# Attention's correction products in 32-row tiles, two heads at a time

### What is the reference?

```python
x = x + attn_a(layernorm(x))     # 16 heads of 16, shared query and key
x = x + ffn(layernorm(x))        # FP4 block quantised, 704 hidden
x = x + attn_b(layernorm(x))     # the stage that is changed
x = x + ffn(layernorm(x))

# attn_b, 16 heads; content of 16 and rotary of 32 per head
kv_c = rms(x @ W_kv) * g_kv;  q_c = x @ W_q
q = concat(q_c @ W_qdec, rope(q_c @ W_qrope))
k = concat(kv_c @ W_kdec, rope(x @ W_krope))
scores = q @ k.T / sqrt(48)               # causal
out = softmax(scores) @ (kv_c @ W_vdec) @ W_o
```

### Which lines change?

The operand `QX` (shared by the four heads, 128 rows with zeros) and the four copies of `KX` (one for each head, 128 rows) become 128-row operands in which head `s` owns rows `32s` to `32s+31`: the odd rows of both hold the content parts, brought by one strided copy each, and the even rows hold ones against the one-hot maxima. The rest product of head `s` uses those 32 rows alone. Steps E go in pairs: both main products, then both rests, into two banks. X steps are placed behind odd E steps only. VectorE's product now writes all 128 rows of `QX`, from the transposed maxima (interleaved with ones) and `REST`, and so waits for the copies itself.

```diff
-        while g < 3 and x < n_x and x * (n_e - E_ALONE - E_LAST) < n_x * (i + 1 - E_ALONE):
+        while i % 2 and g < 3 and x < n_x and x * (n_e - E_ALONE - E_LAST) < n_x * (i + 1 - E_ALONE):
...
-        SEL = sb("SEL", [32, 4])
+        ONE_HOT = sb("ONE_HOT", [P, NT])
+        REST = sb("REST", [P, T], F16)
...
-        KX = sb("KX", [P, G, T], F16)
+        KX = sb("KX", [P, T], F16)
...
-        NM = sb("NM", [P, G, NT])
+        NM = sb("NM", [P, G, 16, 2])
...
-                sp.dma_start(QX[32:96, :], CLQ[:, :]).then_inc(extras_in, 16)
-                for s in range(G):
-                    sp.dma_start(KX[32 + 16 * s:48 + 16 * s, s, :],
-                                 CHK[16 * s:16 * s + 16, :]).then_inc(extras_in, 16)
+                sp.dma_start(REST[1:P:2, :], CLQ[:, :]).then_inc(extras_in, 16)
+                sp.dma_start(KX[1:P:2, :], CHK[:, :]).then_inc(extras_in, 16)
...
-                    free(u)
                     o = ring(u, kind)
+                    if kind != "E" or i % 2 == 0:
+                        free(u)
...
-                        tr(o[0:32, 0:P], NM[:, :, :].rearrange("p s t -> p (s t)"), IDF[:, :]).then_inc(nm_psum, 1)
-                    elif kind == "E":
+                        tr(o[:, 0:P], NM[:, :, :, :].rearrange("p s t e -> p (s t e)"), IDF[:, :]).then_inc(nm_psum, 1)
+                    elif kind == "E" and i % 2 == 0:
...
+                        pair = (s, o), (s + 1, ring(u + 1, kind))
+                        for head, bank in pair:
+                            if head > s:
+                                free(u + 1)
+                            mm(bank[:, 0:q1 - q0], kk[:, head, kt * P:(kt + 1) * P], q[:, head, q0:q1],
+                               start=True, stop=False)
                         if i == 0:
                             pe.wait_ge(mrow_ready, 1)
-                            pe.wait_ge(extras_in, 16 * 5)
-                        mm(o[:, 0:q1 - q0], kk[:, s, kt * P:(kt + 1) * P], q[:, s, q0:q1], start=True, stop=False)
-                        mm(o[:, 0:q1 - q0], KX[:, s, kt * P:(kt + 1) * P], QX[:, q0:q1],
-                           start=False, stop=True).then_inc(e_psum, 1)
-                        if s == G - 1 and n >= 1:
+                            pe.wait_ge(extras_in, 16 * 2)
+                        for head, bank in pair:
+                            rows = slice(32 * head, 32 * head + 32)
+                            mm(bank[:, 0:q1 - q0], KX[rows, kt * P:(kt + 1) * P], QX[rows, q0:q1],
+                               start=False, stop=True, tile_position=(32 * head, 0)).then_inc(e_psum, 1)
+                        if s == G - 2 and n >= 1:
                             values(n - 1)
...
                         dve.wait_ge(nm_psum, 1)
-                        ve.tensor_tensor(QX[0:32, :].rearrange("p (j n) -> p j n", j=NT),
-                                         o[0:32, 0:P].unsqueeze(1).broadcast_to([32, NT, P]),
-                                         DELTA[:, :].unsqueeze(2).broadcast_to([32, NT, P]),
+                        dve.wait_ge(extras_in, 16 * 2)
+                        ve.tensor_tensor(QX[:, :].rearrange("p (j n) -> p j n", j=NT),
+                                         o[:, 0:P].unsqueeze(1).broadcast_to([P, NT, P]),
+                                         REST[:, :].rearrange("p (j n) -> p j n", j=NT),
                                          ALU.mult).then_inc(mrow_ready, 1)
```

More of the change, by code:

```diff
@@ L168, in build @@
 def build(nc, x, wsh, bsh, wv, bv, wo, bo, wkv, gkv, wkd, wvd, wq, wqd, wkr, wqr, wob, wg, wu, wd,
-          cosT, sinT, delta8, sel4, y):
+          cosT, sinT, delta8, one_hot, y):
     ctx = ExitStack()
@@ L596, in group_phase @@
                     stack((n + 1) % 4)
-                sp.wait_ge(extras_in, 16 * 5)
+                sp.wait_ge(extras_in, 16 * 2)
                 close(p)
@@ L614, in _ @@
             load(RAW_WQR, wqr)
-            load(SEL[:, :], sel4)
+            load(ONE_HOT[:, :], one_hot)
             load(RAW_WKD[0:RKV, :], wkd)
@@ L663, in weights @@
                 yield 0.0
-                for m in (VB[:, :, :, :, :].rearrange("p a t s d -> p (a t s d)"), KX[:, :, :], QX[:, :],
-                          HQ[:, :, :, :]):
-                    po.memset(m, 0.0).then_inc(rest_zeroed, 1)
+                for m, value in ((VB[:, :, :, :, :].rearrange("p a t s d -> p (a t s d)"), 0.0), (KX[:, :], 1.0),
+                                 (NM[:, :, :, :].rearrange("p s t e -> p (s t e)"), 1.0), (HQ[:, :, :, :], 0.0)):
+                    po.memset(m, value).then_inc(rest_zeroed, 1)
                 pool.wait_ge(rest_zeroed, 4)
@@ L845, in attend @@
                         q0, q1, _ = e_range(kt, c)
+                        pair = (s, o), (s + 1, ring(u + 1, kind))
[4 more added lines that the diff above has]
+                               start=True, stop=False)
                         if i == 0:
                             pe.wait_ge(mrow_ready, 1)
-                            pe.wait_ge(extras_in, 16 * 5)
-                        mm(o[:, 0:q1 - q0], kk[:, s, kt * P:(kt + 1) * P], q[:, s, q0:q1], start=True, stop=False)
-                        mm(o[:, 0:q1 - q0], KX[:, s, kt * P:(kt + 1) * P], QX[:, q0:q1],
-                           start=False, stop=True).then_inc(e_psum, 1)
-                        if s == G - 1 and n >= 1:
+                            pe.wait_ge(extras_in, 16 * 2)
[4 more added lines that the diff above has]
+                        if s == G - 2 and n >= 1:
                             values(n - 1)
-                    else:
+                    elif kind == "O":
                         pe.wait_ge(ot_ready, i + 1)
@@ L1353, in project @@
                         if beside:
-                            act.wait_ge(extras_in, 16 * 5)
+                            act.wait_ge(extras_in, 16 * 2)
                         ac.activation(CHI[side][0:64, cols], B7[0:64, :], ACT.Copy,
@@ L1443, in rotated_weights @@
                     chain[0].go(ve.tensor_copy(o[:, :, 1, :], w[:, :, 0, :]))
-                for s in range(G):
-                    chain[0].go(ve.tensor_copy(KX[0:32, s, :], SEL[:, s:s + 1].broadcast_to([32, T])))
+                chain[0].go(ve.tensor_copy(REST[:, :].rearrange("p (j n) -> p j n", j=NT),
+                                           ONE_HOT[:, :].unsqueeze(2).broadcast_to([P, NT, P])))
             def weights():
@@ L1478, in attend @@
                         dve.wait_ge(m_psum, maxima_done(g, kind, i))
-                        out = NM[:, s, qt:qt + 1] if c == 0 else NM2[:, s, qt - 4:qt - 3]
+                        out = NM[:, s, qt, 0:1] if c == 0 else NM2[:, s, qt - 4:qt - 3]
                         ve.tensor_reduce(out, o[:, 0:k1 - k0], AX.X, ALU.max, negate=True).then_inc(m_done, 1)
@@ L1483, in attend @@
                             dve.wait_ge(m_done, G * NCH)
-                        ve.tensor_tensor(NM[:, :, 4:8], NM[:, :, 4:8], NM2[:, :, :], ALU.min).then_inc(nm_ready, 1)
+                        ve.tensor_tensor(NM[:, :, 4:8, 0], NM[:, :, 4:8, 0], NM2[:, :, :], ALU.min).then_inc(nm_ready, 1)
                         yield t + N_LAG + 0.6
                         dve.wait_ge(nm_psum, 1)
-                        ve.tensor_tensor(QX[0:32, :].rearrange("p (j n) -> p j n", j=NT),
-                                         o[0:32, 0:P].unsqueeze(1).broadcast_to([32, NT, P]),
-                                         DELTA[:, :].unsqueeze(2).broadcast_to([32, NT, P]),
+                        dve.wait_ge(extras_in, 16 * 2)
+                        ve.tensor_tensor(QX[:, :].rearrange("p (j n) -> p j n", j=NT),
+                                         o[:, 0:P].unsqueeze(1).broadcast_to([P, NT, P]),
+                                         REST[:, :].rearrange("p (j n) -> p j n", j=NT),
                                          ALU.mult).then_inc(mrow_ready, 1)
@@ L1681, in tables @@
             "delta8": (rows[:, None] % 8 == np.arange(8)[None, :]).astype(np.float32),
-            "sel4": (rows[:, None] // 8 == np.arange(4)[None, :]).astype(np.float32)}
+            "one_hot": (np.arange(128)[:, None] % 32 == 2 * np.arange(8)[None, :]).astype(np.float32)}
 def kernel(**inputs):
```

### What does the profiler show before the change?

The page is one execution under the profiler, slowest core; times in us unless marked ns, Lnnn a source line. Parts: engine busy times, 40 slices in busy tenths (PEclk is TensorE's granted clock), DMA queues, the critical chain, the costliest instruction groups (busy, mean ns, idle before and its releaser), DMA issues.

```text
span 4361.1 us, 59083 instructions
## 1 busy us (share of the span) xinstructions
PE 3328.3 (76%) x21180; PEld 1749.9 (40%) x21180; DVE 2758.4 (63%) x6518; ACT 1540.1 (35%) x3108; POOL 1743.2 (40%) x2542
## 2 busy tenths in 40 slices
PE   5558887778768877688777887678887778778876
PEld 3323443444434434354343444344443444434324
DVE  6844584956759465674657747486584856749437
ACT  2214333333324333233333333333333333333342
POOL 2621262633526143351544515354262633526216
PEclk7779898899879988799888988889898898979988
DMA  1022101121020210202102110112101121020200
GB/s 61 1 62 65 37 4 44 27 66 37 3 70 1 66 37 3 71 13 56 36 14 59 56 30 20 38 34 66 37 3 37 34 66 37 3 70 1 72 23 10
DMA packets 96893, 160.48 MB, mean 37 GB/s; under 512 B 13904, under 2 KB 33232, under 8 KB 95568
## 3 DMA queue, kind: packets, MB, share of 16 engines
q1 hardware_dynamic: 94704, 155.76, 14.0%
q10 hardware_dynamic: 1888, 0.84, 0.1%
HBM read 81.05 MB, written 58.72 MB: 32 GB/s over the span
## 4 chain that ended last, share of the span: by engine, by line
PE 34%; DVE 27%; POOL 14%; issue 12%; ACT 6%; DMA 5%; SPq 1%; POOLq 0%; ACTq 0%; DVEq 0%; another core or an unknown queue 0%
DVE NM L1480 8%; POOL HQ L756 4%; PE PS L1003 3%; PE PS L814 3%; PE PS L849 3%; DMA BIG<-content_parts_d 3%; PE PS L850 3%; PE PS L1138 3%; PE PS L1076 2%; POOL SC L750 2%; PE PS L944 2%; DVE ST L1386 2%; PE PS L1135 2%; PE PS L878 2%; POOL SC L706 1%
## 5 line engine op out<-in xcount | busy, mean ns | idle before, releaser
L1214 ACT ACTIVATE BIG<-PS 128x512 f32<-128x512 f32 (+3 forms) x1536 | 704.4, 489 | 1013.9 <-PE PS L850 1010.8
L1480 DVE TENSOR_REDUCE NM<-PS 128x1 f32<-128x512 f32 (+3 forms) x1536 | 799.0, 546 | 119.4 <-PE PS L835 87.2
L832 PE MATMUL PS<-BIG 128*128 128x512 f16 (+3 forms) x1536 | 485.8, 350 | 307.8 <-DVE NM L1480 228.6
L849 PE MATMUL PS<-BIG 128*128 128x512 f16 (+3 forms) x1536 | 525.6, 349 | 110.0 <-ACT BIG L1214 39.0
L1003 PE MATMUL PS<-WGU_hi,SC 128*128 128x352 f16 x2048 | 489.9, 331 | 59.6 <-DVE SC L1587 44.2
L680 POOL TENSOR_SCALAR_AFFINE_SELECT BIG<-BIG 128x512 f32<-128x512 f32 x256 | 179.4, 701 | 874.9 <-ACT BIG L1214 874.5
L850 PE MATMUL PS<-QX,KX 128*128 128x512 f16 (+3 forms) x1536 | 522.2, 347 | 0.0
L706 POOL TENSOR_TENSOR SC<-SC 128x512 f32<-128x512 f32 x128 | 161.8, 1264 | 760.3 <-DVE SC L1648 760.3
L832 PEld LDWEIGHTS PS<-BIG 128*128 128x128 f16 x1536 | 150.4, 100 | 570.1 <-DVE NM L1480 436.8
L814 PE MATMUL PS<-BIG,VB 128*32 128x512 f32 (+3 forms) x3072 | 362.0, 547 | 19.3 <-POOL BIG L680 19.1
L750 POOL TENSOR_TENSOR SC<-SC 128x352 f16<-128x352 f32 x256 | 238.2, 930 | 337.7 <-DVE SC L1424 327.9
(11 more groups left out here) (213 smaller groups left out, 6022.1 us busy)
## 6 DMA issues: line engine op xcount, KB each, us to landing
BIG<-rope_parts_d SPq DMA_DIRECT2D x192, 256.0 KB, 3.9
rope_parts_d<-SC SPq DMA_DIRECT2D x128, 256.0 KB, 2.4
BIG<-content_parts_d SPq DMA_DIRECT2D x128, 128.0 KB, 5.5
XU<-n_L_attn_a_hidden_states SPq DMA_DIRECT2D x8, 1024.0 KB, 6.4
content_parts_d<-SC SPq DMA_DIRECT2D x64, 128.0 KB, 2.6
XV<-XU SPq DMA_DIRECT2D x8, 1024.0 KB, 4.7
out_y<-XV SPq DMA_DIRECT2D x8, 1024.0 KB, 4.5
content_parts_d<-CLQ SPq DMA_DIRECT2D x32, 128.0 KB, 2.6
```

Source lines behind the costliest of these rows:

```text
L832: last = mm(o[:, 0:w], q[:, s, qt * P:(qt + 1) * P], kk[:, s, k0:k1], start=True, stop=not diagonal)
L849: mm(o[:, 0:q1 - q0], kk[:, s, kt * P:(kt + 1) * P], q[:, s, q0:q1], start=True, stop=False)
L1214: ac.activation(PT[:, n % 2, s, 0:q1 - q0], ring(u, kind)[:, 0:q1 - q0], ACT.Exp, scale=SCALE_B).then_inc(e_done, 1)
L1480: ve.tensor_reduce(out, o[:, 0:k1 - k0], AX.X, ALU.max, negate=True).then_inc(m_done, 1)
```

### How long did it take before?

| | before |
|---|---|
| time, median of 3 | 4364.67 us |
| time of the profiled execution | 4363.09 us |
| its span | 4361.1 us |
| mean granted TensorE clock | 0.876 |
| PE busy | 3328.3 us, 76% |
| PE weight loads busy | 1749.9 us, 40% |
| VectorE busy | 2758.4 us, 63% |
| ScalarE busy | 1540.1 us, 35% |
| GpSimd busy | 1743.2 us, 40% |
| PE's share of the chain that ended last | 34% |
| VectorE's share of that chain | 27% |

### What did the forecast say?

TensorE was taken as the busiest engine and main bound, with waits for ScalarE and VectorE between. 4365 - 8 (TensorE net) + 35 (bank waits) gave near 4390 us, 8 times in 10 between 4305 and 4445 us.

### Did it help?

New time over old: 1.0328, so slower.

The kernel after the change takes 4506.16 us (median, 4500.49 to 4510.39) against 4363.66 us before (medians of four runs each): ratio 1.0328, 95% interval 1.0303 to 1.0353, 142.5 us slower. The profiled execution has a span of 4508.6 us against 4361.1 us.

The account below looks back on a forecast made before the run.

Parts of the forecast that it names:

- The overlap of two 32-row rests: On TensorE, two rests on different array rows run side by side, saving 0.16 us for each of 768 pairs, 123 us.
- The steps between tile shapes: On TensorE, each pair has two changes of tile shape at 0.10 us each, 154 us, of which 115 us is new.
- The wait for the banks: Next pair's second score waits for ScalarE's exponent to free its bank: 0.1 us for 384 pairs without values between, some 35 us.
- The rival: On TensorE, row tiles without a gap, rests pair fully, half of 123 us on the path: near 4300 us; faster: 0.34.
- VectorE's product that now waits for the copies: VectorE's product for the maxima's rows waits for the copies, whose number falls from five to two; taken as even.
- the second half of the sum: Costs set against the saved TensorE time: 115 us of new shape steps, some 35 us of bank waits, VectorE's product even.

### Why was the prediction wrong?

The kernel took 4506 us where 4390 was forecast. The main cause of the 142 us that it lost is the order in which two heads are put together in a ring of three banks. With the operands, the copies and the full-row rests of the kernel before, and only this order, the kernel took 4462.5 us: 96 of the 142 us. Of these, 37 us come with the maxima of the next group being placed behind every second score only (that placement alone: 4403.8 us), and 59 us with the pairs. The last 44 us (4506.2 - 4462.5) come with the 32-row tiles, the new copies and VectorE's product; why they cost that much is argued below and not shown. (The kernel before, measured beside each of these runs, differed by 3 us, so 96 and 44 do not quite make 142.)

The table splits up the time from the first to the last TensorE matmul of each trace, by the starts of consecutive ones, in us. Streaming is counted at the clock granted at that moment: one cycle a column in 16 bit (0.215 us for 512), two in a record in 32 bit (0.216 us for 256), as the pitches at full clock show. Other products are those of the other stages and the maxima's scores. A step is up to 0.105 us more where the tile shape changes. The values' tiles overlap and are counted as they start. The remainder is waits, with some 60 us of gaps under 0.05 us in it. The columns are the kernel before, the maxima's placement alone, the pairs on full rows with it, and the kernel after the change.

```
                          before   X placed   + pairs   + row tiles (= after)
scores and rests             539        542       537        425
other products              2105       2109      2111       2147
values                       318        315       321        333
steps between shapes          98         97        96        216
waits and small gaps        1277       1318      1373       1365
sum                         4337       4381      4438       4486
```

Point by point:

- The overlap of two 32-row rests, forecast at 123 us of TensorE: right. In the trace after the change the second rest of a pair starts 0.003 us after the first, and the scores and rests stream for 112 us less than in the same order on full rows (537 to 425), at a lower clock. The Trainium skill, TensorE: Matmul & The Clock Gate, Part 3, says that small matmuls on different row groups run together, about 4 ns apart, and under "Why this matters for your kernels" that a single one with 32 rows takes as long as one with 128. This trace agrees on both: 0.003 us, and 0.39 us for a 32-row rest of 512 columns at the full clock against 0.38 us for a 128-row one before.
- The steps between tile shapes, forecast at 0.10 us each and 115 us new ones: right. At 512 columns and full clock the rest now starts 0.312 us after the main product, and what follows 0.315 us after the rest, against 0.216 us; together 118 us more than before (98 to 216). So TensorE gains nothing, about 0 us where -8 us was forecast. With row tiles and no overlap, one head at a time, the kernel took 4554.1 us; the steps grew to 372 us there, and the clock was the lowest, 0.848.
- The wait for the banks, put at 35 us: right in kind, too small in size. It was priced as 0.1 us for each of the 384 pairs that follow another pair directly, for ScalarE alone. With the pairs alone the kernel lost 59 us. By the starts in the traces, the waits ahead of the fourth head's score, the one that was priced, grew from 36 to 93 us when the pairs were put in; where it shows undisturbed, in the first group after the change, that score starts 0.76 us after the third head's, 0.54 us later than it could. The waits ahead of the second head's score grew from 30 to 47 us, those ahead of rests from 9 to 26 us, and those ahead of the values from 5 to 23 us, as the values now stand one step earlier and wait for GpSimd's causal mask. Waits elsewhere fell, ahead of the first head's score above all (38 to 12 us). The same rule of three banks holds for VectorE, which the forecast left out: behind a run of maxima a pair's second score waited 1.25 us for one. On the page the waits ahead of the main scores grew, from before to after the whole change, from 39.0 to 88.4 us for ScalarE and from 37.4 to 73.3 us for VectorE.
- When each head's rest was put back directly behind its main product inside the pair, only 14 of the 59 us came back (4448.7 us). So most of the price lies in where the second head stands: directly behind the first, with no other stage's products between them to cover the first exponent. A fourth bank, or a table of times set anew for pairs, was not tried. The Trainium skill, TensorEngine Tiling (Array Packing), Restrictions and Gotchas, warns that row tiling increases the pressure on PSUM, as different row tiles write to different banks. Here two of three banks belong to one pair, but with full rows they do so too, with 156.1 us of waits ahead of the main scores against 165.9: the pressure came with the pairs, and little of it with the tiles.
- The placement of the maxima was put at nothing; alone it cost 37 us. The waits grew by 41 us in it (1277 to 1318).
- The clock was put at nothing too. It fell from 0.876 to 0.863, while the same order on full rows had 0.882. Between those two kernels scores and rests fell by 112 us, steps rose by 120 us, waits fell by 8 us, and what grew is the same other work at the lower clock: 36 us of other products and 12 us of values, together 48 us where the medians differ by 44 us. That is an account, not a proof. Issuing the first main product of each pair twice lifted the clock after the change to 0.878, with 38 us less for other products and values, but the waits shrank by 20 us less than in the full-row kernel with the same addition, and the two kernels grew by about the same, 38.5 and 40.8 us. Whether another clock would give the 44 us back stays open.
- The rival, in which the array takes row tiles without a gap and the kernel ends near 4300 us, has its premise refuted by the 0.10 us in front of and behind each pair of rests.
- VectorE's product that now waits for the copies was taken as even. Its idle time ahead rose from 25.4 to 31.8 us over 32 groups (23.5 us of it for the copies), with its duration unchanged (1.22 us for 128 rows, 1.21 us for 32). The rests waited 16.2 us for it in all, as they did in the same order on full rows (16.1 us, for copies and product). It is small, but the copies were not tried alone.

The step that failed is the second half of the sum, what comes besides the work of TensorE. The bank wait was 59 us and not 35; with that alone the sum would still have ended near 4415 us, inside the range up to 4445. What carried the time out to 4506 us are two terms that were put at nothing: 37 us for the placement of the maxima, and 44 us that came with the row tiles though overlap and steps cancelled, most likely through the clock. That slower was thought the likeliest of the three outcomes was borne out, and so was the balance of overlap against steps, but a loss of 142 us was not in it.

### What carries over to other kernels?

Pairing two matmuls so that their tiles overlap changes when banks come free, for every engine that empties them. Before pairing, count the banks in the ring and follow each next product to the step whose bank it takes: with three banks a pair leaves one, and its second product waits for what stood two steps ahead of the pair, with nothing left between the two to cover that wait. Look also at what else moves with the pair: here the values, and the maxima between the scores. Set against one saved matmul a step of 0.10 us into the tile shape and one out of it; at 512 columns (0.215 us) that is nothing won, and at 128 to 384 columns (0.05 to 0.16 us) it is a loss, unless three or four tiles share the two steps.

The last clause is an estimate from these pitches; more than two tiles were not tried. And if a change of shape forces a change of order, time the order alone first: here a run with full rows held two thirds of the outcome.

### What did the runs show of the hardware?

- A change between 128-row and 32-row tiles costs about 0.10 us in either direction at the full clock (0.312 and 0.315 us against 0.216 us for 512 columns), as the change to the values' 32-column tiles already did (0.309 us). Two 32-row rests on different rows start 0.003 us apart.
- In the order of the change the mean granted clock was 0.882 on full rows and 0.863 with 32-row tiles; with the first full-array product of each pair issued twice it was 0.887 and 0.878. With row tiles one at a time it was 0.848. Time at the lower level, 1.2 GHz, is 1053, 1235, 1018, 1107 and 1385 us by 2 x (1 - clock) x span. No run isolates what sets it.
- Adding 768 full products, 123 us of TensorE at full clock, to an engine that is busy 75 to 76% of the span cost 38.5 and 40.8 us, one third: shorter waits made up for most of the rest (51 and 71 us), and after the change less time for other products and values, at the higher clock, for 38 us.
